# One core, cross-attention by int8-style products and a routed expert layer: the order of the constants on GpSimd, of the first loads on SP, and of two VectorE steps

## The chip, the cores and the metric

The kernel runs on one core of one Trainium2 chip. The metric is the device time of one execution in microseconds (us). The kernel before was run three times for it, with a median of 676.0 us (673.56, 676.0 and 677.34). All times in the trace count from the start of the span of one profiled execution.

## What is computed

For x of shape 4 x 512 x 512 (B = 4 entries of T = 512 rows, D = 512), the reference is, cut to what matters:

```
def smooth_quant_linear(x, w):              # x [T, D], w [O, D]
    amax_x = max(abs(x), axis=0); amax_w = max(abs(w), axis=0)
    s  = maximum(sqrt(maximum(amax_x, EPS) / maximum(amax_w, EPS)), EPS)
    xs = x / s; ws = w * s
    x_scale = maximum(max(abs(xs), axis=-1), EPS) / 127; w_scale likewise
    return round(xs / x_scale) @ round(ws / w_scale).T * x_scale * w_scale.T
def expert(x, w1, w2):                      # w1 512 x 512, w2 512 x 256
    gate, up = split(smooth_quant_linear(x, w1))
    return smooth_quant_linear(silu(gate) * up, w2)
x = x + tanh(g_xattn) * vmap(expert)(layernorm(x), fside, ctx)
x = x + tanh(g_ffn) * moe(layernorm(x))     # 32 experts, top 8 cut at a sum of 0.8
```

`layernorm` is (x - mean) / sqrt(var + 1e-5) over the last axis.

## The kernel before, in words

The program is written engine by engine: each of SP (`sync`), GpSimd (`gpsimd`, POOL in the profile), ScalarE (`scalar`, ACT), TensorE (`tensor`, PE) and VectorE (`vector`, DVE) has one list of instructions, which it works off in the order written. A wait for a semaphore stops everything behind it on that engine. There is no planner: the order is written out by hand.

The work has two phases. In the first, up to about 324 us, the four batch entries go through two quantised products each, `front` (weights w1, 512 wide) and `back` (w2, 256 wide), one step of one entry beside one of another: a stretch written out for entry 0 and the start of entry 1, then a loop over B - 2 entries (`entries`), then the last ones. Behind that the router's choices become a table of tiles. In the second phase a loop of 34 trips of two tiles gathers 128 rows for each tile, multiplies them with one expert's weights and adds the results to the output with an indirect DMA.

The start is what the change touches. Entry 0 of `front` goes like this:

- SP (lines 326 to 328) loads the router's weights `gwT` and the two gate values `gates`, three DMAs that count `consts_loaded` to 48. Then `load_x(0)` (line 334) loads the 512 rows of entry 0 (1 MB) in one DMA, `load_w(front, 0)` (line 338) the first weights (1 MB), `load_x(1)` waits until x(0) has landed, and `load_w(back, 0)` loads w2 (0.5 MB). `next_w(front, 0)` waits for the scaled weights.
- GpSimd (lines 412 to 452) makes the constants: 9 memsets, 6 iotas, 3 `affine_select`, and 2 more iotas over `dump`. Each counts `pool_consts` up by one, to 20. Then come two DMAs of zeros into the spare rows of `rows` and `out` (lines 451, 452). After these, GpSimd does the small powers (`inverse_std` line 456, `square_root` line 460) and `scale_weights` (line 465).
- VectorE waits for `pool_consts` 20 (line 986) and for the tanh of the gates (line 1138). Then `statistics` (lines 994 to 1000) makes mean and variance of each row out of four tiles of 128 rows, `weight_maxima` (line 1009) the column maxima of the weights, `mean_over_std` (line 1004) the factor -mean/deviation, for which it waits for `inverse_std` on GpSimd, `activation_maxima` (line 1014) the column maxima of the normalised rows, and `column_ratio` (lines 1021 to 1030) the ratio whose root GpSimd then takes.
- ScalarE waits for `consts_loaded` 48, takes the tanh (line 585), waits for `pool_consts` 5, and then normalises the four tiles of entry 0 (line 596).
- TensorE waits for `pool_consts` 20 and `consts_loaded` 48 (lines 750, 751), then for both column maxima, and turns them (line 759). Its further work in phase one that is spoken of below: line 764 spreads a scale over the partitions, 791 turns rounded rows, 803 is the quantised product, 813 and 822 turn the second normalised rows and make the router's logits.

Lines that order the start on VectorE (1138 to 1144):

```
dve.wait_ge(act_consts, 1)
nc.vector.memset(keep[:], 1.0)
statistics(front, 0)
weight_maxima(front, 0)
mean_over_std(front, 0)
activation_maxima(front, 0)
column_ratio(front, 0)
```

Of the kernel before, what the change touches and what calls it, by code (L numbers as in the profile page):

```python
# [27 lines left out]
P = 128  # L28
# [15 lines left out]
TOP_K = 8  # L44
# [8 lines left out]
def build(nc, x, w1, w2, g_x, g_f, gate_w, gate_up_t, down_t, out):  # L53
# [21 lines left out]
    with ExitStack() as ctx:  # L75
# [6 lines left out]
        def sem(name):  # L82
            return ctx.enter_context(nc.semaphore(name))
# [161 lines left out]
        vec = sem("vec")  # L245
        x_loaded = sem("x_loaded")
        for v, side in ((front, "f"), (back, "b")):
            v.w_loaded = sem(f"{side}_w_loaded")
# [76 lines left out]
        def _(sp):  # L325
            sp.dma_start(gwT[:], gate_w.rearrange("(c p) e -> p c e", p=P)).then_inc(consts_loaded, 16)
            sp.dma_start(gates[:, 0:1], g_x).then_inc(consts_loaded, 16)
            sp.dma_start(gates[:, 1:2], g_f).then_inc(consts_loaded, 16)

            def load_x(b):  # L330

                if b > 0:
                    sp.wait_ge(x_loaded, 16 * b)
                sp.dma_start(x_in[:, b], x[b].rearrange("(t p) d -> p t d", p=P)).then_inc(x_loaded, 16)

            def load_w(v, b):
                src = w1 if v is front else w2
                sp.dma_start(v.w_in[:], src[bass.ds(b, 1)].rearrange("a (t p) d -> p (a t) d", p=P)).then_inc(v.w_loaded, 16)
# [29 lines left out]

            load_x(0)
            load_w(front, 0)  # L370
            load_x(1)
            load_w(back, 0)
# [38 lines left out]
        def _(pool):  # L411
            pool.memset(zrow[:], 0.0).then_inc(pool_consts, 1)
            pool.memset(half[:], 0.5).then_inc(pool_consts, 1)
            pool.memset(neghalf[:], -0.5).then_inc(pool_consts, 1)
            pool.memset(magic[:], MAGIC).then_inc(pool_consts, 1)
            pool.memset(nmagic[:], -MAGIC).then_inc(pool_consts, 1)
            pool.memset(ones[:], 1.0).then_inc(pool_consts, 1)
            pool.memset(one_e[:], 1.0).then_inc(pool_consts, 1)
            pool.memset(ident[:], 0.0).then_inc(pool_consts, 1)
            pool.memset(carry[:], 1.0).then_inc(pool_consts, 1)  # L420
            pool.iota(iota_e[:], [[1, E]], base=0, channel_multiplier=0,
                      allow_small_or_imprecise_dtypes=True).then_inc(pool_consts, 1)
            pool.iota(iota_lo[:], [[1, P], [0, TOP_K]], base=0, channel_multiplier=0,
                      allow_small_or_imprecise_dtypes=True).then_inc(pool_consts, 1)
            pool.iota(iota_hi[:], [[1, TILES], [0, 2]], base=0, channel_multiplier=0,
                      allow_small_or_imprecise_dtypes=True).then_inc(pool_consts, 1)
            pool.iota(pidx[:], [[P, 2]], base=0, channel_multiplier=1,
                      allow_small_or_imprecise_dtypes=True).then_inc(pool_consts, 1)
            pool.iota(dump[:], [[0, TILES // 2], [P // 2, 2]], base=0, channel_multiplier=1,
                      allow_small_or_imprecise_dtypes=True).then_inc(pool_consts, 1)  # L430
            pool.iota(label[:], [[-P, NK]], base=N, channel_multiplier=-1,
                      allow_small_or_imprecise_dtypes=True).then_inc(pool_consts, 1)
            pool.wait_ge(pool_consts, 15)
            pool.affine_select(out=ident[:], in_=ident[:], compare_op=ALU.not_equal, fill=1.0,
                               base=0, pattern=[[-1, P]], channel_multiplier=1).then_inc(pool_consts, 1)

            pool.affine_select(out=tri[:], in_=ones[:], compare_op=ALU.is_gt, fill=0.0,
                               base=0, pattern=[[1, P]], channel_multiplier=-1).then_inc(pool_consts, 1)

            pool.affine_select(out=carry[:], in_=carry[:], compare_op=ALU.not_equal, fill=0.0,  # L440
                               base=0, pattern=[[0, TT], [1, TOP_K]], channel_multiplier=0).then_inc(pool_consts, 1)
            pool.wait_ge(pool_consts, 18)
            pool.iota(dump[0:P // 2, :], [[0, TILES // 2], [-(P // 2), 2]], base=P // 2, channel_multiplier=1,
                      allow_small_or_imprecise_dtypes=True).then_inc(pool_consts, 1)
            pool.wait_ge(pool_consts, 19)
            pool.iota(dump[P // 2:P, :], [[0, TILES // 2], [P // 2, 2]], base=0, channel_multiplier=1,
                      allow_small_or_imprecise_dtypes=True).then_inc(pool_consts, 1)
            pool.wait_ge(pool_consts, 20)


            pool.dma_start(rows[N:N + P, :], zrow[:]).then_inc(added[0], 16)
            pool.dma_start(out[N:N + P, :], zrow[:, 0:D]).then_inc(added[1], 16)

# [50 lines left out]

            inverse_std(front, 0)
            square_root(front, 0)
            scale_weights(front, 0)
# [72 lines left out]
        def _(act_e):  # L580
# [5 lines left out]
            act_e.wait_ge(act_consts, 1)  # L586
            act_e.wait_ge(pool_consts, 5)

# [160 lines left out]
        def _(pe):  # L749
            pe.wait_ge(pool_consts, 20)  # L750
            pe.wait_ge(consts_loaded, 48)
            pe.sem_inc(y_filled, 2)
# [83 lines left out]
            def entries(b, last):  # L836
# [11 lines left out]
                if not last:  # L848
                    column_scales(front, b + 2)

            with pe.Fori(0, B - 2) as b:
                entries(b, False)
# [115 lines left out]
        def _(dve):  # L968
# [16 lines left out]
            dve.sem_inc(comb_stored, 16)  # L985
            dve.wait_ge(pool_consts, 20)

            def statistics(v, b):
                if v is front:
                    dve.wait_ge(x_loaded, 16 * b + 16)  # L990
                for t in range(TT):
                    if v is back:
                        dve.wait_ge(x2_ready, TT * b + t + 1)
                    step(nc.vector.bn_stats(v.bn[:, t, :], back.prod[:, t, :] if v is back else x_rows(b, t)))
                settle()
                dve.sem_inc(passed, 1)
                for t in range(TT):
                    step(nc.vector.bn_aggr(v.mv[:, t, :], v.bn[:, t, :]))
                settle()
                nc.vector.tensor_scalar(v.veps[:], v.mv[:, :, 1], EPS_LN, None, ALU.add).then_inc(v.var_ready, 1)  # L1000
# [136 lines left out]

            dve.wait_ge(act_consts, 1)
            nc.vector.memset(keep[:], 1.0)
            statistics(front, 0)  # L1140
            weight_maxima(front, 0)
            mean_over_std(front, 0)
            activation_maxima(front, 0)
# [17 lines left out]
            scale_x(front, 1)  # L1161
            row_scales(front, 1)
            before = count[0]

# [223 lines left out]
```

## Time and profile before

| what | value |
|---|---|
| median of three runs | 676.0 us (673.56 to 677.34) |
| the profiled execution, its own time | 677.89 us |
| its span in the profile | 676.2 us |
| PE busy | 485.5 us (72%) |
| VectorE busy | 358.9 us (53%) |
| ScalarE busy | 305.0 us (45%) |
| GpSimd busy | 290.3 us (43%) |
| mean granted TensorE clock | 0.852 |

How to read it: the span is the time from the first instruction to the last in the trace, and the execution's own time is 1.7 us longer. Busy times are shares of the whole span, over stages that have different limits; no engine is busy throughout. What a step at the start is worth is read from the chain of waits that ended last, and from the timeline of its first microseconds. The granted clock is 1.00 at 2.4 GHz and 0.50 at 1.2 GHz.

### The profile page before, as it was taken

Reading aid. Unit: us, or ns where it says so; the run is one execution under the profiler, and the core shown is the slowest. Engines: PE = TensorE matmul, PEld = TensorE weight load, DVE = VectorE, ACT = ScalarE, POOL = GpSimd, SP = SyncE. Lnnn points to the kernel's source line nnn. Section 1 sums busy time; section 2 is a strip of 40 time slices with the busy share of each in tenths; the row PEclk is TensorE's granted clock in tenths of the full one; section 3 lists DMA queues with packets and bytes.
Section 4 is the critical chain, followed back from the end, with each engine's and each line's share of the span. In section 5 each row is a group of like instructions: output and inputs, shape, how many; then the busy total and the mean of one; then the engine's idle time right before and its main releaser. Section 6 shows DMA issues by size and latency. Waiting matters only on the chain.

```text
span 676.2 us, 11455 instructions
## 1 busy us (share of the span) xinstructions
PE 485.5 (72%) x2166; PEld 338.2 (50%) x2167; DVE 358.9 (53%) x940; ACT 305.0 (45%) x596; POOL 290.3 (43%) x262
## 2 busy tenths in 40 slices
PE   0335476458557557146599699999999999899992
PEld 0223444436534536034375466666666666565671
DVE  3485778888796671899232344344433343243430
ACT  0145285267166343046253455445555445345541
POOL 7031534525146221200343555655655554455563
PEclk9998678659567655559699999999999999999997
DMA  7039231014004003000268799999999998989874
GB/s 253 0 129 329 70 125 63 0 49 172 0 0 151 9 4 125 4 0 0 68 151 196 175 248 260 245 249 276 273 252 252 249 258 207 235 203 241 191 126 77
DMA packets 57453, 100.02 MB, mean 148 GB/s; under 512 B 9120, under 2 KB 27552, under 8 KB 57440
## 3 DMA queue, kind: packets, MB, share of 16 engines
q1 hardware_dynamic: 41648, 61.16, 27.8%
q0 software_dynamic: 15792, 38.71, 27.5%
q8 instruction: 5, 0.08, 0.1%
q14 instruction: 8, 0.07, 0.0%
HBM read 72.83 MB, written 27.02 MB: 148 GB/s over the span
## 4 chain that ended last, share of the span: by engine, by line
PE 34%; DVE 18%; DMA 18%; issue 11%; ACT 8%; POOL 6%; POOLq 2%; DVEq 1%; ACTq 1%
DMA out_rows<-f_grid,tok_out 14%; PE pH L920 13%; DMA got<-rows,tok_now 3%; PE pB L822 3%; PE pT L908 3%; POOL b_grid L465 2%; PE pT L791 2%; DVE rmax L1056 2%; DVE f_cmax L1014 2%; ACT f_grid L612 2%; ACT f_qT L628 2%; PE pB L936 1%; PE pB L941 1%; PE pB L939 1%; PE pB L942 1%
## 5 line engine op out<-in xcount | busy, mean ns | idle before, releaser
L920 PE MATMUL pH<-wgu,f_grid 128*128 x552 | 193.2, 493 | 0.3
L554 POOL DMA_INDIRECT out_rows<-f_grid,tok_out x68 | 113.4, 1668 | 58.1 <-ACT f_grid L726 35.2
L920 PEld LDWEIGHTS pH<-wgu,f_grid 128*128 128x128 f32 x552 | 100.0, 191 | 60.3 <-issue 5.6
L541 POOL DMA_INDIRECT got<-rows,tok_now x71 | 70.7, 996 | 99.1 <-PE pT L908 63.3
L1321 DVE TENSOR_TENSOR hT_low<-pA,hT_high 128x256 fp32r<-128x256 f32 x68 | 28.9, 425 | 107.3 <-ACT hT_high L714 107.3
L1315 DVE TENSOR_TENSOR f_grid<-f_grid,pH 128x192 f32<-128x192 f32 x69 | 24.5, 354 | 70.6 <-ACT f_grid L718 68.9
L908 PE MATMUL pT<-ident,got 128*128 128x128 f32 x284 | 44.2, 279 | 16.0 <-DMA got<-rows,tok_now 11.0
L726 ACT ACTIVATE f_grid<-pB,wt 128x512 f32<-128x512 f32 x68 | 46.8, 688 | 19.2 <-PE pB L942 19.0
L908 PEld LDWEIGHTS pT<-ident,got 128*128 128x128 f32 x284 | 34.9, 142 | 29.6 <-DMA got<-rows,tok_now 14.0
L718 ACT ACTIVATE f_grid<-pH 128x192 f32<-128x192 f32 x69 | 22.6, 327 | 59.6 <-PE pH L920 59.4
L724 ACT ACTIVATE tok_out<-tok_i 128x1 int32 x68 | 13.6, 201 | 77.9 <-DMA out_rows<-f_grid,tok_out 66.2
L936 PE MATMUL pB<-d_high,hT_high 128*128 x68 | 43.8, 645 | 4.4 <-issue 4.3
L699 ACT ACTIVATE f_grid<-pT 128x512 f32<-128x512 f32 x70 | 41.8, 598 | 6.4 <-PE pT L908 6.4
L478 POOL TENSOR_TENSOR b_prod<-b_prod,x_in 128x512 f32<-128x512 f32 x16 | 19.8, 1269 | 46.8 <-DVE b_prod L1071 46.8
L709 ACT ACTIVATE d_high<-wd (+1 forms) x32 | 33.9, 1059 | 10.8 <-issue 6.4
L1331 DVE TENSOR_TENSOR d_low<-wd,d_high (+1 forms) x32 | 22.3, 696 | 30.7 <-issue 29.8
L693 ACT ACTIVATE f_qT<-f_qT,label 128x1024 f16<-128x1024 f16 x16 | 18.4, 1151 | 29.0 <-DVE f_qT L1267 28.7
L894 PE MATMUL pB<-f_grid,f_qT 128*128 128x192 f16 x128 | 17.1, 284 | 19.4 <-ACT f_qT L693 19.3
L460 POOL TENSOR_TENSOR root<-ratio,half 128x4 f32<-128x4 f32 (+1 forms) x8 | 6.8, 854 | 53.9 <-DVE ratio L1030 53.9
L759 PE MATMUL pA<-ident,f_cmax 128*128 128x128 f32 x32 | 7.1, 397 | 30.3 <-DVE f_cmax L1014 28.9
L714 ACT ACTIVATE hT_high<-pA 128x256 fp32r<-128x256 f32 x68 | 25.7, 378 | 6.7 <-PE pA L928 6.7
L939 PE MATMUL pB<-d_high,hT_high 128*128 x68 | 26.9, 395 | 0.0
(208 smaller groups left out, 1009.7 us busy)
## 6 DMA issues: line engine op xcount, KB each, us to landing
wgu<-in_L_ffn_gate_up_proj SPq DMA_DIRECT2D x128, 192.0 KB
wd<-in_L_ffn_down_proj SPq DMA_DIRECT2D x32, 256.0 KB
wd<-in_L_ffn_down_proj SPq DMA_DIRECT2D x64, 128.0 KB
x_in<-in_x SPq DMA_DIRECT2D x4, 1024.0 KB, 5.7
w_in<-in_fside_BxS2xS SPq DMA_DIRECT2D x4, 1024.0 KB, 5.5
out_rows<-b_prod SPq DMA_DIRECT2D x4, 1024.0 KB, 4.3
rows<-x2n SPq DMA_DIRECT2D x4, 1024.0 KB, 4.2
w_in<-in_ctx SPq DMA_DIRECT2D x4, 512.0 KB, 4.1
```

Source lines behind the costliest of these rows:

```text
L541: pool.indirect_dma_start(out=got[q][:], out_offset=None, in_=rows, in_offset=bass.IndirectOffsetOnAxis(ap=tok_now[q][:, 0:1], axis=0)).th ...
L554: pool.indirect_dma_start(out=out, out_offset=bass.IndirectOffsetOnAxis(ap=tok_out[q][:, 0:1], axis=0), in_=yy[q], in_offset=None, compute ...
L699: nc.scalar.activation(gT[q], pT[q][:].rearrange("p (c t) -> p c t", c=DC), ACT.Copy).then_inc(gT_ready, 1)
L709: nc.scalar.activation(d_high[:, bass.ds(e % RING, 1)], wd[:, bass.ds(e % RING, 1)], ACT.Copy).then_inc(high_ready, 1)
L714: nc.scalar.activation(hT_high[q][:], pA[q][:, 0:2 * P].rearrange("p (c t) -> p c t", c=2), ACT.Copy).then_inc(hT_high_ready, 1)
L726: nc.scalar.activation(yy[q], pB[q][:], ACT.Copy, scale=wt[:, bass.ds(i, 1)]).then_inc(y_ready, 1)
L908: mm = nc.tensor.transpose(pT[q][:, c * P:(c + 1) * P], got[q][:, c * P:(c + 1) * P], ident[:])
L920: mm = nc.tensor.matmul(pH[q][:, 0:GU], gT[q][:, c, :], wgu[:, bass.ds(slot, 1), c, :], start=(c == 0), stop=(c == DC - 1))
L936: nc.tensor.matmul(dst, hT_high[q][:, 0, :], d_high[:, bass.ds(slot, 1), 0, :], start=True, stop=False)
L939: nc.tensor.matmul(dst, hT_high[q][:, 1, :], d_high[:, bass.ds(slot, 1), 1, :], start=False, stop=False)
L1315: nc.vector.tensor_tensor(hh[q][:, 0:F], gs[q], pH[q][:, F:GU], ALU.mult).then_inc(hh_ready, 1)
L1321: nc.vector.tensor_tensor(hT_low[q][:], pA[q][:, 0:2 * P].rearrange("p (c t) -> p c t", c=2), hT_high[q][:].bitcast(F32), ALU.subtract).th ...
```

## The change

GpSimd makes `neghalf`, `half`, `magic`, `nmagic` and `ident` first, counted on a new semaphore `pool_first` (to 6), does the first `inverse_std`, and only then the other constants (`other_constants`, counted on `pool_consts` to 13) with the two DMAs of zeros. The first iota over the whole of `dump`, which two later ones overwrite, is dropped. SP loads entry 0 in four DMAs of 128 rows, each with a semaphore of its own, ahead of everything; then the weights, then the three loads of constants; `load_x(1)` no longer waits. TensorE and VectorE wait for `pool_consts` and `consts_loaded` only ahead of the loop over entries; ScalarE still waits for `consts_loaded` at its start. VectorE does `statistics` tile by tile as they land, and `mean_over_std` ahead of `weight_maxima`.

```
+        x_first = [sem(f"x_first{t}") for t in range(TT)]
+        pool_first = sem("pool_first")
...
         def _(sp):
-            sp.dma_start(gwT[:], gate_w.rearrange("(c p) e -> p c e", p=P)).then_inc(consts_loaded, 16)
-            sp.dma_start(gates[:, 0:1], g_x).then_inc(consts_loaded, 16)
-            sp.dma_start(gates[:, 1:2], g_f).then_inc(consts_loaded, 16)
+            for t in range(TT):
+                sp.dma_start(x_in[:, 0, t], x[0, t * P:(t + 1) * P, :]).then_inc(x_first[t], 16)
             def load_x(b):
-                if b > 0:
-                    sp.wait_ge(x_loaded, 16 * b)
+                if b > 1:
+                    sp.wait_ge(x_loaded, 16 * (b - 1))
...
-            load_x(0)
             load_w(front, 0)
+            sp.dma_start(gwT[:], gate_w.rearrange("(c p) e -> p c e", p=P)).then_inc(consts_loaded, 16)
+            sp.dma_start(gates[:, 0:1], g_x).then_inc(consts_loaded, 16)
+            sp.dma_start(gates[:, 1:2], g_f).then_inc(consts_loaded, 16)
             load_x(1)
             load_w(back, 0)
...
         def _(pool):
-            pool.memset(zrow[:], 0.0).then_inc(pool_consts, 1)
-            pool.memset(half[:], 0.5).then_inc(pool_consts, 1)
...
-            pool.iota(dump[:], [[0, TILES // 2], [P // 2, 2]], base=0, channel_multiplier=1,
...
-            pool.dma_start(rows[N:N + P, :], zrow[:]).then_inc(added[0], 16)
-            pool.dma_start(out[N:N + P, :], zrow[:, 0:D]).then_inc(added[1], 16)
+            pool.memset(neghalf[:], -0.5).then_inc(pool_first, 1)
+            pool.memset(half[:], 0.5).then_inc(pool_first, 1)
+            pool.memset(magic[:], MAGIC).then_inc(pool_first, 1)
+            pool.memset(nmagic[:], -MAGIC).then_inc(pool_first, 1)
+            pool.memset(ident[:], 0.0).then_inc(pool_first, 1)
+            pool.wait_ge(pool_first, 5)
             pool.affine_select(out=ident[:], in_=ident[:], compare_op=ALU.not_equal, fill=1.0,
-                               base=0, pattern=[[-1, P]], channel_multiplier=1).then_inc(pool_consts, 1)
...
+                               base=0, pattern=[[-1, P]], channel_multiplier=1).then_inc(pool_first, 1)
+
+            def other_constants():
+                pool.memset(zrow[:], 0.0).then_inc(pool_consts, 1)
+                pool.memset(ones[:], 1.0).then_inc(pool_consts, 1)
+                pool.memset(one_e[:], 1.0).then_inc(pool_consts, 1)
+                pool.memset(carry[:], 1.0).then_inc(pool_consts, 1)
...
+                pool.wait_ge(pool_consts, 9)
...
+                pool.wait_ge(pool_consts, 13)
+                pool.dma_start(rows[N:N + P, :], zrow[:]).then_inc(added[0], 16)
+                pool.dma_start(out[N:N + P, :], zrow[:, 0:D]).then_inc(added[1], 16)
...
             inverse_std(front, 0)
+            other_constants()
             square_root(front, 0)
             scale_weights(front, 0)
...
             act_e.wait_ge(act_consts, 1)
-            act_e.wait_ge(pool_consts, 5)
+            act_e.wait_ge(pool_first, 6)
...
         def _(pe):
-            pe.wait_ge(pool_consts, 20)
-            pe.wait_ge(consts_loaded, 48)
+            pe.wait_ge(pool_first, 6)
...
+            pe.wait_ge(consts_loaded, 48)
+            pe.wait_ge(pool_consts, 13)
             with pe.Fori(0, B - 2) as b:
                 entries(b, False)
...
-            dve.wait_ge(pool_consts, 20)
             def statistics(v, b):
-                if v is front:
-                    dve.wait_ge(x_loaded, 16 * b + 16)
+                first = v is front and isinstance(b, int) and b == 0
+                if v is front and not first:
+                    dve.wait_ge(x_loaded, 16 * b)
                 for t in range(TT):
+                    if first:
+                        dve.wait_ge(x_first[t], 16)
...
-            dve.wait_ge(act_consts, 1)
             nc.vector.memset(keep[:], 1.0)
             statistics(front, 0)
+            mean_over_std(front, 0)
             weight_maxima(front, 0)
-            mean_over_std(front, 0)
             activation_maxima(front, 0)
...
             row_scales(front, 1)
+            dve.wait_ge(act_consts, 1)
+            dve.wait_ge(pool_consts, 13)
             before = count[0]
```

The iotas in `other_constants`, left out here, are those of before with the same shapes: `iota_e`, `iota_lo`, `iota_hi`, `pidx`, `label`, then `affine_select` for `tri` and `carry`, and the two half-height iotas over `dump`, with a wait ahead of each.

## Rows read from the trace of the kernel before

**Rows 1.** Chain of waits, 0 to 52 us: start us, us, what.

```profile
9.73 1.16 POOL dump L446
...
11.04 2.36 DVE bn L994 x4
...
14.13 3.52 DVE f_cmax L1009
...
17.84 2.93 ACT f_grid L596 x4
...
20.80 3.63 DVE f_cmax L1014
```

**Rows 2.** Timeline, 0 to 12.6 us: start us, us, engine, line, operation.

```profile
0.83 0.55 POOL L412 MEMSET zrow<- 128x544 f32 x1 [0.29 <-POOLq L1377]
0.83 0.46 SPq L326 DMA_DIRECT2D gwT<-in_L_ffn_gate_weight  x1
...
2.36 0.43 SPq L334 DMA_DIRECT2D x_in<-in_x  x1
2.84 0.51 SPq L338 DMA_DIRECT2D w_in<-in_fside_BxS2xS  x1
...
4.19 0.20 ACT L585 ACTIVATE tg<-gates 128x2 f32<-128x2 f32 x1 [1.85 <-DMA gates<-in_g_ffn]
...
6.27 1.16 POOL L429 IOTA dump<- 128x192 f32 x1
...
8.17 0.37 SPq L334 DMA_DIRECT2D x_in<-in_x  x1
...
8.58 0.51 SPq L338 DMA_DIRECT2D w_in<-in_ctx  x1
...
11.98 0.57 POOL L452 DMA_DIRECT2D out_rows<-zrow  x1
```

**Rows 3.** Tile views, 0 to 60 us: issue to landing of x_in, w_in and gates.

```profile
DMA to landing us min/median/max: 5.5/5.7/8.4
...
DMA to landing us min/median/max: 5.2/6.9/8.0
...
DMA to landing us min/median/max: 2.1/2.2/2.3
```

**Rows 4.** Stretches: us, busy by engine, PEclk, DMA share, GB/s.

```profile
2.00:3.00 1.00, 0.00 (x0) 0.00 (x0) 0.00 (x0) 0.34 (x1) 1.00 (x2) 1.00 0.46 64
3.00:4.00 1.00, 0.00 (x0) 0.00 (x0) 0.00 (x0) 0.00 (x0) 1.00 (x1) 1.00 0.57 62
```

**Rows 5.** Timeline, 14 to 29 us, the small steps between VectorE and GpSimd.

```profile
14.21 1.04 POOL L456 TENSOR_TENSOR rstd<-veps,neghalf 128x4 f32<-128x4 f32 x1 [1.66 <-DVE veps L1000]
17.56 0.15 DVE L1004 SCALAR_TENSOR_TENSOR nmr<-mv,rstd 128x4 f32<-128x4 f32 x1
...
28.46 1.02 POOL L460 TENSOR_TENSOR root<-ratio,half 128x4 f32<-128x4 f32 x1 [13.21 <-DVE ratio L1030]
```

**Rows 6.** Lines 472 and 465 on GpSimd: ns min/median/max, first and last start us.

```profile
L472 POOL TENSOR_TENSOR b_grid<-sg,f_prod x16: 725/728/735, 60.1 to 220.9; 128x256 f32<-128x256 f32 x16
...
L465 POOL TENSOR_TENSOR b_grid<-w_in,b_s_row x16: 716/728/1262, 76.4 to 236.4; 128x256 f32<-128x256 f32 x16
```

**Rows 7.** Stretches, lines 822, 813, 791 alone: PE, PEld, PEclk, DMA, GB/s.

```profile
94.30:114.80 20.50, 3.98 (x32) 3.86 (x32) 1.00 0.28 104
254.70:302.50 47.80, 7.13 (x32) 7.15 (x32) 0.50 0.13 46
...
94.30:114.80 20.50, 2.30 (x16) 1.94 (x16) 1.00 0.28 104
254.70:302.50 47.80, 4.16 (x16) 3.38 (x16) 0.50 0.13 46
...
94.30:114.80 20.50, 4.74 (x32) 3.45 (x32) 1.00 0.28 104
190.00:210.40 20.40, 5.58 (x24) 4.87 (x24) 0.50 0.12 30
```

More of the change, by code:

```diff
@@ L411, in _ @@
         def _(pool):
-            pool.memset(zrow[:], 0.0).then_inc(pool_consts, 1)
-            pool.memset(half[:], 0.5).then_inc(pool_consts, 1)
[L414 to L426, printed above, removed]
@@ L427, in _ @@
-            pool.iota(pidx[:], [[P, 2]], base=0, channel_multiplier=1,
-                      allow_small_or_imprecise_dtypes=True).then_inc(pool_consts, 1)
-            pool.iota(dump[:], [[0, TILES // 2], [P // 2, 2]], base=0, channel_multiplier=1,
-                      allow_small_or_imprecise_dtypes=True).then_inc(pool_consts, 1)
-            pool.iota(label[:], [[-P, NK]], base=N, channel_multiplier=-1,
-                      allow_small_or_imprecise_dtypes=True).then_inc(pool_consts, 1)
@@ L433, in _ @@
-            pool.wait_ge(pool_consts, 15)
-            pool.affine_select(out=ident[:], in_=ident[:], compare_op=ALU.not_equal, fill=1.0,
-                               base=0, pattern=[[-1, P]], channel_multiplier=1).then_inc(pool_consts, 1)
[L437 to L448, printed above, removed]
@@ new lines, in _ @@
+            pool.affine_select(out=ident[:], in_=ident[:], compare_op=ALU.not_equal, fill=1.0,
+                               base=0, pattern=[[-1, P]], channel_multiplier=1).then_inc(pool_first, 1)
[4 more added lines that the diff above has]
+                pool.memset(carry[:], 1.0).then_inc(pool_consts, 1)
+                pool.iota(iota_e[:], [[1, E]], base=0, channel_multiplier=0,
+                          allow_small_or_imprecise_dtypes=True).then_inc(pool_consts, 1)
+                pool.iota(iota_lo[:], [[1, P], [0, TOP_K]], base=0, channel_multiplier=0,
+                          allow_small_or_imprecise_dtypes=True).then_inc(pool_consts, 1)
+                pool.iota(iota_hi[:], [[1, TILES], [0, 2]], base=0, channel_multiplier=0,
+                          allow_small_or_imprecise_dtypes=True).then_inc(pool_consts, 1)
+                pool.iota(pidx[:], [[P, 2]], base=0, channel_multiplier=1,
+                          allow_small_or_imprecise_dtypes=True).then_inc(pool_consts, 1)
+                pool.iota(label[:], [[-P, NK]], base=N, channel_multiplier=-1,
+                          allow_small_or_imprecise_dtypes=True).then_inc(pool_consts, 1)
+                pool.wait_ge(pool_consts, 9)
+                pool.affine_select(out=tri[:], in_=ones[:], compare_op=ALU.is_gt, fill=0.0,
+                                   base=0, pattern=[[1, P]], channel_multiplier=-1).then_inc(pool_consts, 1)
+                pool.affine_select(out=carry[:], in_=carry[:], compare_op=ALU.not_equal, fill=0.0,
+                                   base=0, pattern=[[0, TT], [1, TOP_K]], channel_multiplier=0).then_inc(pool_consts, 1)
+                pool.wait_ge(pool_consts, 11)
+                pool.iota(dump[0:P // 2, :], [[0, TILES // 2], [-(P // 2), 2]], base=P // 2, channel_multiplier=1,
+                          allow_small_or_imprecise_dtypes=True).then_inc(pool_consts, 1)
+                pool.wait_ge(pool_consts, 12)
+                pool.iota(dump[P // 2:P, :], [[0, TILES // 2], [P // 2, 2]], base=0, channel_multiplier=1,
+                          allow_small_or_imprecise_dtypes=True).then_inc(pool_consts, 1)
+                pool.wait_ge(pool_consts, 13)
+                pool.dma_start(rows[N:N + P, :], zrow[:]).then_inc(added[0], 16)
+                pool.dma_start(out[N:N + P, :], zrow[:, 0:D]).then_inc(added[1], 16)
```

## The prediction

> **What bounds the kernel now.** I read the chain of waits first, because a step at the start is worth only what it takes off the chain. Over its first 21 us the chain is a single file: GpSimd's constants to the last `dump` iota, which ends at 10.89, then VectorE's statistics from 11.04, the weights' maxima (3.5 us), ScalarE's four normalised tiles (2.93 us), and the activations' maxima from 20.80 [rows 1]. Nothing overlaps in it. Then the timeline of the same stretch shows what else could have held VectorE: x(0) was issued at 2.36 and lands 5.7 later (rows over all four loads give 5.5 to 8.4; SP issues the next one, which waits for it, at 8.17), so at 8.07 [rows 2, 3]. The data lies there for 2.9 us while GpSimd finishes tables that nobody needs yet. Behind 20.80 all engines of entry 0 hang on the chain, so I count the gain at that point, and then ask whether it survives.
>
> **The rows' four DMAs.** Five DMAs are issued in SP's five first slots in either kernel. Before they are three small ones, x(0) at 2.36 and the weights at 2.84; after they are the four quarters of x(0), from 0.83, and the weights, again at 2.84 [rows 2]. So the data of x(0) starts 2.36 - 0.83 = 1.53 us earlier. x(0) landed at 8.07 and the weights at 2.84 + 8.0 = 10.84 (the late load of those in the view), 2.77 us for the second megabyte [rows 2, 3]: the queue works in order, and 256 KB cost it 0.69 us, more than the 0.5 between issues. I take the last quarter at 8.07 - 1.53 = 6.5, the earlier ones about 0.7 apart, the weights at 10.84 - 1.53 = 9.3. Bounds for the last quarter: 5.5 if the ramp is short, and 8.1 if its own issue at about 2.4 needs the 5.7 of a whole load.
>
> **Statistics.** One tile takes 2.36 / 4 = 0.6 us. Three are done when the last lands; the last ends at 7.2 instead of 13.40 [rows 1]. From there to GpSimd's start of the inverse deviation is 14.21 - 13.40 = 0.81, the power takes 1.04 [rows 1, 5], and the factor some 0.25 with its dispatch: ready at 9.3. GpSimd has made its six early constants (five short ones and a select, well under 2 us) and waits for the variance.
>
> **Mean over deviation first.** It takes the weights' maxima out of the single file. They now run from 9.3, when the weights have landed too, to 9.3 + 3.6 = 12.9, beside ScalarE's tiles. Without another gate the tiles would be done at 9.4 + 2.9 = 12.3, and the activations' maxima would start at 12.95: a gain of 7.85.
>
> **The new wait.** ScalarE still stands at the tanh until the gate values land, and their DMAs are now behind 2 MB in SP's queue. All of ScalarE's normalising is queued behind this. The trace of before doesn't show these loads in that place. The DMA engines were 0.46 and 0.57 busy in the two microseconds that moved them [rows 4], so about 1.0 us behind the weights: 9.3 + 1.0 = 10.3. Low end: 9.8, half of that. High end: a fresh round trip of 2.3 [rows 3], 11.6. I take 10.3, since the queue works in order without a gap. Then 0.2 for the tanh [rows 2] and some 0.1 of dispatch: the tiles run from 10.6 to 13.5 and the maxima start at 13.55. **Gain 20.80 - 13.55 = 7.25 us.** With 11.6 for the constants it is 5.95; with x late (8.1: factor at 10.9, weights' maxima to 14.5) it is 6.3; with neither gate 7.85.
>
> **GpSimd's tables.** The whole list took from 0.83 to 12.55, 11.7 us [rows 2]. Less the dropped iota of 1.16 and about 0.6 for what goes ahead, 10.0 us remain, both DMAs of zeros among them, from 9.2 to 19.2. Behind them GpSimd must take the root, which came 28.46 - 20.80 = 7.66 after the start of the activations' maxima [rows 1, 5]: now due at 21.2. I cost the tables at nothing, for these 2.0 us of cover hide them; without it, each microsecond comes off the gain. ScalarE's copy of the scale and `scale_weights` follow only later, so the root is the first to be late.
>
> **The edits at no cost.** x(1) and w2 go out some 3 us earlier, behind everything that entry 0 needs, and nobody waits for them before 42 us. TensorE's and VectorE's waits for the tables move to the loop over entries, some 60 us after the tables are done. The zeros are written at about 18 instead of 12 to 14, and needed after 324.
>
> **Sum.** 677.9 - 7.25 = 670.6 for the profiled execution's own time. That one stands 1.9 above the median of 676.0, so against the median the forecast is **668.7 us**. About 0.5% (3.4 us) is what a measurement of this kernel can tell from no change.
>
> **Rivals.**
>
> *Each DMA pays its fixed time in series.* A load of 64 KB took 2.1 us from issue to landing, as did the gate values [rows 3]. With 0.5 for the other 192 KB, four quarters one after another take 4 x 2.6 and end at 11.2; the weights follow at 15.9 (2.1 + 2.6 more), their maxima end at 19.5, the gain is 1.3: **674.7**. Against it: three loads were issued and landed between 0.83 and 4.19 [rows 2], which is 3.4 us and not 6.5. The Trainium skill speaks against the change here (DMA: Bandwidth & Descriptors, "Anatomy of one DMA — SWDGE (gpsimd) path" and "Measured (HBM→SBUF, 128 partitions, SWDGE, issued from GpSimd)"): each DMA costs about 2.0 us fixed, and one should batch to 1 MiB or more; an estimate from that page for 256 KB is 2.6 us each, and by it alone the quarters would lose time. The trace shows the fixed parts overlapped. Chance 0.03.
>
> *The constants share the queue with x(1) and w2 instead of going ahead of them.* w2 landed at 8.58 + 6.9 = 15.5 [rows 2, 3]; 1.5 off for the earlier start and 1.4 for the 0.5 MB of zeros that no longer share gives 12.6, the constants 13.6, tiles to 16.8: gain 3.95, **672.0**. Against it is that x(0) and the weights landed one after the other. Chance 0.05.
>
> *GpSimd's tables hold the root.* One GpSimd product that beside VectorE took 1262 ns instead of 728 shows that such a stretch exists; another stayed within 725 to 735 over 16 [rows 6]. If an iota or a DMA of zeros had to stand until both reductions of 3.6 us are over, 7.2 - 2.0 = 5.2 would be lost: gain 2.05, **673.9**. Chance 0.04.
>
> *TensorE's clock falls otherwise (the other side).* Lines 822, 813 and 791 took 3.98, 2.30 and 4.74 us with a granted clock of 1.00 (2.4 GHz), and 7.13, 4.16 and, for 24 of 32, 5.58 (7.4 for all) at 0.50 (1.2 GHz) [rows 7]. A stage of one entry that loses the high level costs up to 3.1 + 1.9 + 2.7 = 7.7. The place is the product and logits stage, which had it from 94 to 115, and where TensorE had been working without long gaps. One stage lost makes 676.4; two lost are 15.4 - 7.25 = 8.2: **684.2**. It decides from 1.4 stages on (7.25 + 3.4). For it: everything comes at other moments. Against it: the order and the gaps between TensorE's pieces stay as they were, and three runs differ by 3.8 us in all. Chance 0.04 for one stage, 0.04 for two.
>
> **Chances.** The forecast has 0.80: of it 0.78 is faster by over 0.5%, 0.02 within. Constants sharing: 0.03 and 0.02. Serial DMAs 0.03, tables 0.04 and one clock stage 0.04 are within 0.5%. Two stages, 0.04, are slower. Faster 0.81, same 0.15, slower 0.04. Range: gain 7.85 and 2.9 us of scatter and clock give 665.3; gain 5.95 and 2.4 of the same give 672.5, which takes in the sharing of constants. The rest lies outside.
>
> **What the profile after should show.** Statistics of the first tile at about 4 to 5 and of the last ending near 7.2; `rstd` at about 8; VectorE's weights' maxima at 9.3 beside ScalarE's tiles; the tanh near 10.3 with ScalarE waiting for the gates' DMA; the activations' maxima at 13.5; GpSimd idle before the root at 21.2. From there every stage should be 7 us earlier, to the end. The prediction fails if the quarters land after 9, if the tanh comes after 12, if the root starts when the zeros' DMA ends, or if the later stages give the shift back.

## The result, and the profile after

The changed kernel takes 670.2 us in the median of eight runs (667.76 to 671.95); the kernel before, run beside it, takes 675.75 (673.56 to 680.18). The ratio is 0.9904, with a 95% interval of 0.988 to 0.9927: by this ratio 6.5 us faster, between 4.9 and 8.1 (the two medians differ by 5.55). The forecast was 668.7 us and 7.25 us faster. The profiled execution's own time is 669.6 us and its span 667.9, against 677.89 and 676.2. One execution of the changed kernel in a later set took 1011.59 us, where the others took 669.88 to 672.02, and stands in no median or ratio below.

The chain of waits of the changed kernel, 0 to 20 us (start us, us, what), stands where [rows 1] stood:

```profile
0.83 0.40 SPq L329
...
3.73 1.17 SPq L372
...
4.95 8.31 DMA gates<-in_g_ffn
...
13.28 0.21 ACT tg L586
...
13.52 2.94 ACT f_grid L597 x4
...
16.48 3.63 DVE f_cmax L1018
```

GpSimd's tables, the statistics and the weights' maxima are gone from the chain. What took their place is one DMA of 0.5 KB, the second gate value, issued at 4.95 and landed at 13.26. (The tanh waits for one count over all three small loads, and the profile puts the end of that wait down to the one issued last; which of the three was behind, it doesn't say.) The timeline of the same stretch (start us, us, engine, line, operation) shows the rest, and answers [rows 2] and [rows 5]:

```profile
0.83 1.83 SPq L329 DMA_DIRECT2D x_in<-in_x  x4
...
2.71 0.43 SPq L339 DMA_DIRECT2D w_in<-in_fside_BxS2xS  x1
...
3.65 1.43 DVE L998 BATCH_NORM_STATS2 bn<-x_in 128x6 f32<-128x512 f32 x2 [2.00 <-DMA x_in<-in_x]
...
5.93 1.38 DVE L998 BATCH_NORM_STATS2 bn<-x_in 128x6 f32<-128x512 f32 x2 [0.85 <-DMA x_in<-in_x]
5.98 0.61 SPq L335 DMA_DIRECT2D x_in<-in_x  x1
...
8.12 1.04 POOL L456 TENSOR_TENSOR rstd<-veps,neghalf 128x4 f32<-128x4 f32 x1 [6.40 <-DVE veps L1004]
...
9.20 0.16 DVE L1008 SCALAR_TENSOR_TENSOR nmr<-mv,rstd 128x4 f32<-128x4 f32 x1 [1.16 <-POOL rstd L456]
...
10.43 3.63 DVE L1013 TENSOR_REDUCE f_cmax<-w_in 128x512 f32<-128x2048 f32 x1 [1.08 <-DMA w_in<-in_fside_BxS2xS]
...
13.28 0.20 ACT L586 ACTIVATE tg<-gates 128x2 f32<-128x2 f32 x1 [10.95 <-DMA gates<-in_g_ffn]
...
24.14 1.04 POOL L460 TENSOR_TENSOR root<-ratio,half 128x4 f32<-128x4 f32 x1 [5.09 <-DVE ratio L1034]
```

The statistics end at 7.3 and the factor is ready at 9.36, as forecast. Then ScalarE stands for 4 us with everything it needs but the gate values, which it doesn't need for the tiles at all. The activations' maxima start at 16.48 instead of 20.80: the start gained 4.3 us, not 7.25. GpSimd was idle for 5.1 us before the root, so the tables held nothing up.

How these 4.3 us became 6.5 over the whole is the second question. I took the start of the same instruction in each trace and subtracted its time in the first trace of the kernel before; the last two lines are second traces, from runs described below. ("SiLU" is the product of a value with its sigmoid inside the expert; PSUM is where TensorE's results lie.)

| instruction, its time in the first trace of before | first maxima out of PSUM, 26.5 | entry 2's scales, 190.3 | product, 216.8 | row maxima, 229.1 | table done, 321.7 | last SiLU, 661.8 |
|---|---|---|---|---|---|---|
| changed kernel, first trace | -4.32 | -4.24 | -4.16 | -6.13 | -6.88 | -8.17 |
| changed kernel, second trace | -5.51 | -5.46 | -5.41 | -5.44 | -5.41 | -6.11 |
| kernel before, second trace | +0.02 | +0.01 | +0.11 | -1.86 | -2.59 | -2.35 |

For nearly 200 us behind the start the gain is carried along within 0.2 us. Around 220 the first trace of the changed kernel gains 2 us more, but so does the kernel before against itself.

### The profile page after: what moved, and what is told of

It is laid out like the page before. It is cut to its first block, busy times and chain, and to the rows that moved or that the text cites. A ratio compares the mean times of both kernels' runs of the same rounds, so it can differ in the third digit from the quotient of the medians.

```text
span 667.9 us, 11460 instructions
## 1 busy us (share of the span) xinstructions
PE 481.5 (72%) x2166; PEld 336.4 (50%) x2167; DVE 359.3 (54%) x940; ACT 304.4 (46%) x596; POOL 290.5 (43%) x261
## 4 chain that ended last, share of the span: by engine, by line
PE 33%; DMA 19%; DVE 18%; issue 12%; ACT 8%; POOL 5%; POOLq 2%; DVEq 1%; ACTq 1%; SPq 1%
DMA out_rows<-f_grid,tok_out 16%; PE pH L922 12%; PE pB L822 2%; PE pT L910 2%; PE pT L791 2%; POOL b_grid L465 2%; DVE rmax L1060 2%; DVE f_cmax L1018 2%; ACT f_grid L613 2%; DMA got<-rows,tok_now 2%; ACT f_qT L629 1%; DMA gates<-in_g_ffn 1%; ACT b_grid L613 1%; PE pA L764 1%; PE pB L938 1%
## 5 line engine op out<-in xcount | busy, mean ns | idle before, releaser
L725 ACT ACTIVATE tok_out<-tok_i 128x1 int32 x68 | 13.6, 201 | 77.1 <-DMA out_rows<-f_grid,tok_out 68.5
L943 PE MATMUL pB<-d_high,hT_low 128*128 x68 | 26.9, 395 | 0.0
L939 PE MATMUL pB<-d_low,hT_high 128*128 x68 | 26.6, 392 | 0.0
```

The lines of the kernel that those rows point to most:

```text
L939: nc.tensor.matmul(dst, hT_high[q][:, 0, :], d_low[:, bass.ds(slot, 1), :], start=False, stop=False)
L943: nc.tensor.matmul(dst, hT_low[q][:, 0, :], d_high[:, bass.ds(slot, 1), 0, :], start=False, stop=False)
```

## The experiments

All are edits of the changed kernel, but for two repeats: of the kernel before, and of the changed kernel itself. The number to read is the start of the activations' maxima ("maxima" below). In the changed kernel the stages up to 217 us follow it within 0.2 us; several variants give back 0.5 to 0.8 us of it by then, and the one with x(0) in one DMA 1.7. In the loop of tiles, from 322 us to the last SiLU, the traces of the variants gain up to 2.1 us or lose up to 4.1 against the first trace of before. So a median tells little of a step of 2 us at the start, and the start is read from the trace.

### The tanh behind the tiles

```
-            act_e.wait_ge(consts_loaded, 48)
-            nc.scalar.activation(tg[:], gates[:], ACT.Tanh).then_inc(act_consts, 1)
-            act_e.wait_ge(act_consts, 1)
             act_e.wait_ge(pool_first, 6)
...
             normalise(front, 0)
+            act_e.wait_ge(consts_loaded, 48)
+            nc.scalar.activation(tg[:], gates[:], ACT.Tanh).then_inc(act_consts, 1)
+            act_e.wait_ge(act_consts, 1)
             copy_s(front, 0)
```

> Theory G (the gate): in the changed kernel ScalarE stood at the tanh until the gate values landed at 13.26 us, and this alone set the start of the tiles. With the wait and the tanh behind the four tiles, the tiles start when the factor is ready, at 9.4, and the activations' maxima start when the weights' maxima end, at 14.1 instead of 16.48: 2.4 us earlier, and the median 2.4 us under that of the changed kernel (about 667.8). Rival W (the stream of loads is what is late, the gate only went with it): the tiles start earlier, but the activations' maxima not before 16. Rival C (the later stages give it back by another pattern of the granted clock): the maxima start at 14.1, and the span is not shorter.

Measured: maxima at 14.00, median 670.75 (669.58 to 671.98), ratio 0.9912 (0.9885 to 0.994). Its timeline:

```profile
8.98 1.28 ACT L594 ACT_TABLE_LOAD   x1 [8.85 <-DVE nmr L1008]
...
10.28 2.93 ACT L594 ACTIVATE f_grid<-x_in,nmr,rstd 128x512 f32<-128x512 f32 x4
10.39 3.68 DVE L1013 TENSOR_REDUCE f_cmax<-w_in 128x512 f32<-128x2048 f32 x1 [1.49 <-DMA w_in<-in_fside_BxS2xS]
...
14.00 3.61 DVE L1018 TENSOR_REDUCE f_cmax<-f_grid 128x512 f32<-128x2048 f32 x1
```

The tiles no longer wait for the gate values, and the maxima start as the weights' maxima end: theory G holds for the start, W falls. The activation function's table, which the tanh had loaded while ScalarE stood idle, is now loaded between factor and tiles, for 1.28 us, still in the cover of the weights' maxima. The median did not show the 2.4 us: the forecast was 667.8, and a ratio 2.4 us below the changed kernel's would be 0.9869, outside this run's interval. The span is 667.9 in both traces, as rival C had it. But the later stages of phase one give little back: of the 2.5 us at the maxima 2.1 are left at 217 us and 2.0 at 322, and 1.5 go in the loop of tiles. Against the second trace of the changed kernel (maxima at 15.28, below) the step was worth 1.3 us and not 2.5.

### The constants' loads first

```
+            sp.dma_start(gwT[:], gate_w.rearrange("(c p) e -> p c e", p=P)).then_inc(consts_loaded, 16)
+            sp.dma_start(gates[:, 0:1], g_x).then_inc(consts_loaded, 16)
+            sp.dma_start(gates[:, 1:2], g_f).then_inc(consts_loaded, 16)
             for t in range(TT):
...
             load_w(front, 0)
-            sp.dma_start(gwT[:], gate_w.rearrange("(c p) e -> p c e", p=P)).then_inc(consts_loaded, 16)
-            sp.dma_start(gates[:, 0:1], g_x).then_inc(consts_loaded, 16)
-            sp.dma_start(gates[:, 1:2], g_f).then_inc(consts_loaded, 16)
```

> The three small loads stand ahead of the four quarters again, the rest is the changed kernel. Theory G: gate values at 4.2 as before, x and weights 1.5 us later than forecast for the changed kernel, so weights at 10.8, factor at 10.9, weights' maxima 10.9 to 14.5, activations' maxima at 14.6: 1.9 us earlier than in the changed kernel. Rival Q (the quarters themselves slow the stream of loads, by 1 us and more at the weights): weights at 12 or later, the activations' maxima at 15.7 or later.

Measured: tanh at 4.19, weights' maxima from 11.39, maxima at 14.99; median 672.87 (669.75 to 674.5), ratio 0.9923 (0.9898 to 0.9948). The maxima are 1.5 us ahead of the first trace of the changed kernel and 0.3 ahead of the second, and 1.5 us of that kernel's earlier x are given up. The weights came 0.6 us later than theory G had them; rival Q had asked for 1.2 and for maxima at 15.7.

### x(0) in one DMA

```
-            for t in range(TT):
-                sp.dma_start(x_in[:, 0, t], x[0, t * P:(t + 1) * P, :]).then_inc(x_first[t], 16)
+            sp.dma_start(x_in[:, 0], x[0].rearrange("(t p) d -> p t d", p=P)).then_inc(x_first[0], 16)
...
-                    if first:
-                        dve.wait_ge(x_first[t], 16)
+                    if first and t == 0:
+                        dve.wait_ge(x_first[0], 16)
```

> x(0) comes in one DMA of 1 MB again, in the place of the four quarters; the rest is the changed kernel. Theory G: the gate values hold the tiles anyway, x lands at about 7 to 7.5, the factor is ready at 11.8, and the activations' maxima start within 1 us of the 16.48 of the changed kernel. Rival Q (the quarters slow the stream): the weights land at 9.3 as forecast instead of 10.4 and the gate values at 10.3 to 11 instead of 13.26, so that the maxima start at about 15.4, 1 us earlier than in the changed kernel.

Measured: statistics from 6.29, the factor ready at 10.8 (9.36 with quarters), tanh at 12.40, maxima at 15.60, median 671.63 (670.42 to 672.54), ratio 0.9924 (0.9899 to 0.9948). Its timeline:

```profile
1.35 0.50 SPq L338 DMA_DIRECT2D w_in<-in_fside_BxS2xS  x1
...
6.29 2.47 DVE L997 BATCH_NORM_STATS2 bn<-x_in 128x6 f32<-128x512 f32 x4 [4.64 <-DMA x_in<-in_x]
...
12.40 0.20 ACT L585 ACTIVATE tg<-gates 128x2 f32<-128x2 f32 x1 [10.06 <-DMA gates<-in_g_ffn]
```

and the weights' row in its list of DMAs, with the time from issue to landing last:

```profile
w_in<-in_fside_BxS2xS SPq DMA_DIRECT2D x1, 1024.0 KB, 7.7
```

So x(0) landed whole at 6.3, ahead of the last quarter of the changed kernel (6.59 and 8.40 in its two traces), and the weights at 9.05 instead of 10.4 and 11.0, for they are issued 1.35 us earlier. This part of rival Q came true; its gate values at 10.3 to 11 did not (12.4), and theory G's "within 1 us" holds (0.9 earlier). What the quarters bring is that the statistics can start at 3.65 and 3.30. The factor came 1.45 us earlier with them in the first trace, and 0.4 later in the second (11.18), so their worth isn't shown; and they cost the weights 1.4 and 1.9 us (at least 0.8 in every variant with quarters).

### The gate values from ScalarE's queue

```
-            sp.dma_start(gates[:, 0:1], g_x).then_inc(consts_loaded, 16)
-            sp.dma_start(gates[:, 1:2], g_f).then_inc(consts_loaded, 16)
...
+            act_e.dma_start(gates[:, 0:1], g_x).then_inc(consts_loaded, 16)
+            act_e.dma_start(gates[:, 1:2], g_f).then_inc(consts_loaded, 16)
             act_e.wait_ge(consts_loaded, 48)
```

> The two loads of gate values are issued from ScalarE's own queue at the start instead of behind the weights; the router's weights stay behind the first weights on SP and still count for the wait. Theory G: they landed at 9.6, so the tanh comes at about 9.7 to 10, the tiles end at 13, and the activations' maxima start at 14.1 behind the weights' maxima, as in the run with the tanh behind the tiles. Rival S (the small descriptors take the engines' time from the big loads wherever they are issued): the weights land later than 10.4 and the maxima start after 15.

Measured: the gate values landed 3.2 and 4.6 us after their issue, the tanh came at 10.72 (now on the router's weights), maxima at 14.11, median 668.5 (667.44 to 672.12), ratio 0.9881 (0.984 to 0.9922). Theory G holds for the maxima; its tanh at 9.7 to 10 was missed by 0.7. Rival S falls with the maxima, though the weights landed at 10.48 and not before 10.4. The factor was 1 us later than in the changed kernel (10.3), hidden behind the weights. Here x(1) goes out at 3.73, earlier than anywhere else, and yet the router's weights, the one small load still ahead of it in SP's queue, landed at 10.70, only 0.2 behind the first weights. So a small load ahead of x(1) is not late in every case.

### x(1) waits for the weights

```
+                if b == 1:
+                    sp.wait_ge(front.w_loaded, 16)
```

> x(1) waits until the first weights have landed; the rest is the changed kernel. Theory S (sharing: the DMA engines are not in step, those that are done with entry 0 go on to x(1) and take the rate of those that are behind, and the gate values count only when the slowest engine has written them): the weights land before 10 and the gate values at 10.5 to 11.5 instead of 10.4 and 13.26, and the activations' maxima start 1.5 to 2.5 us earlier than at 16.48. Rival L (the small loads are late by themselves, 768 pieces of 4 and 128 bytes behind 2 MB): gate values still at about 13, the maxima at 16 to 16.5.

Measured: maxima at 13.63, median 671.21 (668.38 to 674.66), ratio 0.9929 (0.9896 to 0.9962). Its timeline:

```profile
9.92 0.38 SPq L337 DMA_DIRECT2D x_in<-in_x  x1
9.93 3.68 DVE L1015 TENSOR_REDUCE f_cmax<-w_in 128x512 f32<-128x2048 f32 x1 [0.43 <-DMA w_in<-in_fside_BxS2xS]
...
10.43 0.20 ACT L588 ACTIVATE tg<-gates 128x2 f32<-128x2 f32 x1 [8.10 <-DMA gates<-in_g_ffn]
10.67 2.93 ACT L599 ACTIVATE f_grid<-x_in,nmr,rstd 128x512 f32<-128x512 f32 x4
13.63 3.62 DVE L1020 TENSOR_REDUCE f_cmax<-f_grid 128x512 f32<-128x2048 f32 x1
```

The gate values come at 10.43 instead of 13.26, with their place in the queue unchanged: what made them late was what had been released *behind* them. The wait holds back w2 along with x(1), since SP issues it next, so this is 1.5 MB in two loads, and the edit doesn't tell one from the other. Rival L falls. Theory S was a little short: it had the gate values at 10.5 at the earliest and 1.5 to 2.5 us gained, where 2.85 were. The result doesn't rest on one pair of traces: the six traces in which the gate values stand in SP's queue with x(1) right behind them have them at 12.1 to 13.3 (12.4, 12.4, 12.3 and 12.1 with the tanh behind the tiles, x(0) in one DMA, the factor behind the maxima and the tables first), the four with x(1) held back at 10.4 to 11.2. Behind the landing of the weights that is 1.1 to 3.3 us against 0.5 to 0.6. Here is the start that the prediction drew, gate values at 10.3 and maxima at 13.55.

The Trainium skill has a rule that fits (DMA: Bandwidth & Descriptors, "Queues, rings and completion order"): one DMA is split over up to 16 engines, each takes up its own ring in order, and so a completion isn't first in, first out for the engine that issues. The trace agrees. A load counts its semaphore up by 16 as its parts land, and the trace keeps the time of each count. In the first trace of the changed kernel 31 of the 48 counts of the three small loads came before the last of the weights, which were issued ahead of them. 43 had come by 10.78, and the last five only between 12.37 and 13.26. The loads around them show the same lag: thirteen of the weights' sixteen parts had landed by 9.34 and the last three by 10.41, thirteen of x(1)'s by 13.64 and the last three by 15.97. With x(1) and w2 held back all 48 were there by 10.41. So the tanh waited for a few parts that were behind while others of x(1) were landing. That the loads behind cause it is shown; that they do it by taking the rate of the parts that lag is theory S and argued, and why those parts lag is open.

### The factor behind the weights' maxima, and the tables first, with late gate values

The first edit puts `weight_maxima(front, 0)` back ahead of `mean_over_std(front, 0)`, the second `other_constants()` ahead of `inverse_std(front, 0)`.

> The changed kernel with the weights' maxima ahead of the factor again (the third part of the change undone). Theory G: the weights land at 10.4, their maxima end at 14.05, the factor is ready at 14.2 and the tiles run from 14.4 to 17.35, since the gate values are there at 13.3; the activations' maxima start at 17.4, 0.9 us later than in the changed kernel. Rival P (the parts add up as costed without the gate): 3.5 us later.

> The changed kernel with all of GpSimd's tables and the DMAs of zeros ahead of its first power again (the first part undone on GpSimd; VectorE and TensorE still do not wait for them). Theory G: the tables end at 11.5, the inverse deviation at 12.6, the weights' maxima run from 12.8 to 16.4 and the tiles from 13.5 to 16.45, so the activations' maxima start at 16.5, as in the changed kernel: late gate values hide all of it. Rival P: the factor comes 3.3 us later than the 9.2 of the changed kernel, and the maxima with it, at 19.8.

Measured: maxima at 16.80 and 16.40 (changed kernel: 16.48), medians 671.85 (669.87 to 675.94) and 672.72 (669.38 to 676.61), ratios 0.9918 (0.988 to 0.9957) and 0.9941 (0.9911 to 0.9972). The forecast of the first was 0.6 too late, because the weights landed at 10.02 in that run. Against the first trace of the changed kernel the two parts were worth 0.3 us and nothing. But these two runs had their tanh at 12.37 and 12.14 and the tiles only at 13.84 and 13.02, behind the factor, so the gate values held nothing in them. Against the second trace of the changed kernel (maxima at 15.28, tanh at 12.08) the parts were worth 1.5 and 1.1 us. Theory G's "late gate values hide all of it" holds only for gate values as late as 13.3; rival P's 3.5 and 3.3 us are too much in either case.

### The same two with x(1) waiting

> x(1) waits for the first weights, so that the gate values come at 10.4 and hold nothing; beside it the factor stands behind the weights' maxima again. Theory H (the late gate values hid what this part is worth): the weights' maxima run from 9.9 to 13.55, the factor is ready at 13.7, the tiles run from 13.85 to 16.8, and the activations' maxima start at 16.8: 3.2 us later than the 13.63 with x(1) waiting alone. Rival Z (the part is worth nothing in any case, as the 0.3 us with late gate values would say): within 0.5 us of 13.63.

> x(1) waits for the first weights; beside it GpSimd's tables stand ahead of its first power again. Theory H: the inverse deviation is made from 11.65 to 12.7 as in the run with late gate values, the weights' maxima run from 12.8 to 16.4, and the activations' maxima start at 16.4: 2.8 us later than 13.63. Rival Z: within 0.5 us of 13.63.

Measured: maxima at 16.70 and 16.37, medians 674.54 (668.58 to 676.49) and 672.38 (671.99 to 674.59), ratios 0.9953 (0.9921 to 0.9985) and 0.9933 (0.9907 to 0.996). With x(1) waiting alone it was 13.63 and 14.40 in two traces, so the two parts are worth 2.3 to 3.1 and 2.0 to 2.7 us as soon as the gate values are on time. Theory H holds, Z falls.

### The kernel before, the changed kernel and x(1) waiting, once more

> The kernel before, once more, to see which of its times return. Its trace and that of the changed kernel stand 4.3 us apart from 26 to 217 us and 6.9 apart at 320. Theory R (the pattern of the granted clock and the loop of tiles scatter by some us from run to run): this trace lies up to 2 us off the earlier one of the same kernel at 320 and at the end. Rival T (a start 4 us earlier meets a better clock between 217 and 260 every time): this trace agrees with the earlier one within 0.3 us at 217 and at 320.

> The changed kernel once more, beside the kernel before and the one with x(1) waiting on the same chip. Theory R (what the start gains reaches the end, the rest of the 8.2 us between the two first traces is scatter): activations' maxima at 16.3 to 16.8, every stage up to 217 us 4.0 to 4.5 earlier than in the kernel before, and a ratio to the kernel before of 0.9935 (4.3 of 676), with the interval reaching to 0.991 and 0.996. Rival T (2 us more from the later stages each time): 0.9905 or lower.

> The changed kernel with x(1) waiting for the first weights, more rounds. Theory S: gate values at 10.4, activations' maxima at 13.5 to 13.9, 2.8 us ahead of the changed kernel, and a ratio to the kernel before of 0.989 (7.2 of 676), 0.004 below that of the changed kernel in this set. Rival: the loop of tiles scatters by more than that, and the two ratios cannot be told apart.

Measured: the kernel before against itself has a ratio of 1.0002 (0.9966 to 1.0038), which is how well a ratio is known here. Its second trace agrees with the first within 0.1 us up to 217, is 1.9 ahead at 229, 2.6 at 322 (a little past theory R's 2) and 2.35 at the end. The stretches from 220 to 230 us of the first trace of before and then of the second (us, busy by engine, PEclk, DMA share, GB/s):

```profile
220.00:225.00 5.00, 4.09 (x34) 3.86 (x32) 4.07 (x3) 2.58 (x5) 1.46 (x2) 0.90 0.03 11
225.00:230.00 5.00, 3.38 (x16) 2.97 (x15) 1.19 (x4) 1.56 (x2) 0.21 (x1) 0.50 0.00 0
```

```profile
220.00:225.00 5.00, 4.10 (x38) 3.86 (x36) 4.15 (x3) 2.63 (x6) 1.46 (x2) 1.00 0.04 14
225.00:230.00 5.00, 1.85 (x14) 1.61 (x14) 2.40 (x13) 1.56 (x2) 0.70 (x1) 0.76 0.00 0
```

The same program, at the same times within 0.1 us, was granted the high clock for a few microseconds longer in the middle of the logits, and gained 1.9 us. Theory R holds for this point, and T falls: the 2 us by which the first two traces differ beyond the start come without the change too. Over all fourteen traces the step between 217 and 229 us is either 1.9 to 2.0 us of gain or none: it is there in one of two of the kernel before and in eight of twelve with the new start. Whether the earlier start meets it more often can't be told from so few.

The changed kernel: maxima at 15.28 in this trace (16.48 in the first), since the gate values landed at 12.06; ratio 0.9904 (0.9878 to 0.9931). My theory R had asked for maxima at 16.3 to 16.8 and a ratio of 0.9935, so it missed on both, and by the letter the ratio is rival T's. But rival T's mechanism is not in this trace: the gain stays at 5.4 to 5.5 from 26 to 322 us. What I had missed is that the landing of the loads itself scatters by 1.2 us. With x(1) waiting: maxima at 14.40, gate values at 11.2, ratio 0.9888 (0.9863 to 0.9913), median 670.2 against 671.67. Theory S had 10.4, 13.5 to 13.9 and a ratio 0.004 below the changed kernel's; it is 0.0016 below. The rows of the changed kernel, then those with x(1) waiting:

```profile
12.08 0.20 ACT L586 ACTIVATE tg<-gates 128x2 f32<-128x2 f32 x1 [9.74 <-DMA gates<-in_g_ffn]
...
15.28 3.62 DVE L1018 TENSOR_REDUCE f_cmax<-f_grid 128x512 f32<-128x2048 f32 x1 [0.51 <-ACT f_grid L597]
```

```profile
11.21 0.20 ACT L588 ACTIVATE tg<-gates 128x2 f32<-128x2 f32 x1 [8.87 <-DMA gates<-in_g_ffn]
...
14.40 3.63 DVE L1020 TENSOR_REDUCE f_cmax<-f_grid 128x512 f32<-128x2048 f32 x1
```

Over two traces each, x(1) waiting is 1.9 us ahead at the maxima (14.0 against 15.9); the ratios (0.9929 and 0.9888 with it, 0.9904 twice without) can't be told apart.

## Why the prediction was right, and where it wasn't

**What bounds the start.** Right: everything behind 20.80 moved with it, and stayed moved to 217 us within 0.2 in both traces of the changed kernel.

**The four DMAs.** Right in time for the first trace (statistics end at 7.3 against 7.2; 9.1 in the second, where the last quarter landed at 8.40). The quarters were issued 0.47 apart and landed a median of 3.6 us after their issue: four in less than 6 us (7.6 in the second trace), not 10.4, so the rival of fixed costs in series falls. So does, for this kernel, the estimate of 2.6 us each that the prediction worked out from the Trainium skill (DMA: Bandwidth & Descriptors, "Anatomy of one DMA — SWDGE (gpsimd) path", whose figures are for DMAs issued by GpSimd and not by SP): the time of one DMA taken alone doesn't add up over this queue. But the quarters weren't free: the weights were forecast at 9.3 and landed at 10.4 and 11.0, and at 9.05 when x(0) came in one DMA. The forecast had taken their time as the same however x(0) is cut.

**Mean over deviation first.** Right in mechanism, and worth 2.3 to 3.1 us when the gate values are on time; 0.3 or 1.5 when not, by which trace of the changed kernel it is held against.

**The new wait** is the step that was mis-sized. The prediction saw it, put it at 10.3 with ends at 9.8 and 11.6, and it was 13.26 and 12.06, both outside; and the tanh after 12 is one of the signs that the prediction itself named for its failing. In the sum 9.3 + 1.0 both terms were off: the weights by 1.1 and 1.7, and the gate values behind them took 2.8 and 1.1. With x(1) held back they took 0.5 to 0.6 behind weights at 9.9 to 10.6, so the 10.43 of that run meets the forecast of 10.3 by two errors that cancel. The larger failure is "The edits at no cost": "x(1) and w2 go out some 3 us earlier, behind everything that entry 0 needs". They stand behind it in the queue and yet delay it. The rival of constants that share the queue with x(1), given 0.05, had gate values at 13.6 and tiles to 16.8; the first trace has 13.26 and 16.45, the second 12.06 and 15.25, between rival and forecast. At the start it is this rival that happened, wholly or in part, though not by its reckoning: it had w2 landed at 12.6, ahead of the constants, and it landed at 17.3. Its 672.0 stands 1.8 above the measured median.

**GpSimd's tables.** Right: nothing held the root. GpSimd stood idle before it for 5.1 us and, in the second trace, 2.1; with x(1) waiting it was 2.1 and 2.8, near the 2.0 of cover that the prediction counted.

**The sum.** 7.25 forecast, 6.5 measured (4.9 to 8.1), with 4.3 and 5.5 gained at the start in two traces. So the number was better than its working, and in part luck: the start brought 2.3 us less than forecast in the mean of the two, and the ratio's interval is wide enough to hold both. "Every stage 7 us earlier, to the end" wasn't so: 4.2 and 5.4 at 217 us, 8.2 and 6.1 at the last SiLU. What fills the gap between 4.9 at the start and 6.5 overall isn't settled. The kernel before alone scatters by 2.35 us between two traces, and the loop of tiles by 6 over all of them.

**TensorE's clock.** It did fall otherwise, but from trace to trace of one kernel, and by 2 us at one stage, not the 7.7 that bounded it. The prediction took it as a price of moving the work; as far as these traces tell it is scatter of either sign.

## What to carry to other kernels

When a load that nobody waits for is released earlier, ask which small load ahead of it in the queue somebody does wait for: the place in the queue doesn't protect it (10.4 to 11.2 here with the later loads held back, 12.1 to 13.3 without). A wait at the top of an engine's list (here the tanh's) costs nothing while something else is slower, and becomes the bound once that is gone, so move it to just ahead of its first use in the same edit. When several parts of a change stand behind one gate, undoing them one by one shows too little of them (0.3 us here by one trace and 1.5 by another, for a part worth 2.3 to 3.1); take the gate away first and undo them then. And take two traces of each kernel before a step of 1 us at the start is believed.

## What the runs showed of the hardware that was not expected

A load of 0.5 KB behind 2 MB in one queue landed at 13.26 and 12.06 us with another 1.5 MB released behind it, and at 10.43 and 11.2 with that held back. The rate of the queue fell about when the small loads were moved. The stretches of the first trace of the changed kernel (us, busy by engine, PEclk, DMA share, GB/s):

```profile
7.00:8.00 1.00, 0.00 (x0) 0.00 (x0) 0.82 (x6) 0.00 (x0) 0.00 (x0) 1.00 1.03 371
8.00:9.00 1.00, 0.00 (x0) 0.00 (x0) 0.03 (x1) 0.00 (x0) 0.88 (x1) 1.00 1.01 315
9.00:10.00 1.00, 0.00 (x0) 0.00 (x0) 0.16 (x1) 0.00 (x0) 1.00 (x6) 1.00 0.41 96
10.00:11.00 1.00, 0.00 (x0) 0.00 (x0) 0.57 (x1) 0.00 (x0) 1.00 (x2) 1.00 0.85 282
```

From 371 GB/s it goes to 96 between 9 and 10, which is when half of the counts of the three small loads came (24 of 48 between 9.18 and 9.74); with x(1) held back it is 61 there. Small as they are, they had also kept the engines busy for about a microsecond in all in [rows 4]. And the issue of a DMA on SP, 0.40 to 0.51 us for the first six, took 1.17 and 0.99 for the two gate values. That isn't a matter of their size: in other runs a long issue fell on x(1) (1.33) or on w2 (2.00), and in two runs with x(1) held back no load up to the gate values took more than 0.55. The landings of the start scatter: the gate values by 0.8 us between the first two traces with x(1) waiting and by 1.2 between those of the changed kernel, where the last quarter of x(0) also came some 1.8 us later. One trace of the first 15 us is good to one or two microseconds and no better.
